# Reordering the state-space preparation of a two-layer block: partial sums first, B and C expanded early, softplus in halves, first phase and swap early

**Profile.** How to read it: one execution, slowest core, us unless ns; L and a number is a source line. 1 busy time by engine, 2 the same in 40 slices (tenths; PEclk the granted TensorE clock), 3 DMA queues, 4 the chain that set the end, 5 groups by cost and what they waited for, 6 DMA issues and landing times.

```text
span 1583.5 us, 39619 instructions
## 1 busy us (share of the span) xinstructions
PE 1345.4 (85%) x15816; PEld 800.9 (51%) x15816; DVE 1115.0 (70%) x1799; ACT 907.9 (57%) x1523; POOL 448.7 (28%) x421
## 2 busy tenths in 40 slices
PE   5688888898689999998846889888977999999994
PEld 3533332345366666665535333323444676666663
DVE  4677862445389999996565678632354999999937
ACT  3524457533478888884417244563344888888741
POOL 4799920231222222222124000002321222222201
PEclk9689999898689999999967799999987999999997
DMA  5000001300522222221010000000015222222200
GB/s 165 1 2 2 2 7 31 106 1 14 120 55 55 53 60 60 53 54 28 14 54 1 29 2 2 2 1 27 11 36 101 65 58 53 53 53 58 50 2 27
DMA packets 37614, 62.04 MB, mean 39 GB/s; under 512 B 15088, under 2 KB 25072, under 8 KB 36992
## 3 DMA queue, kind: packets, MB, share of 16 engines
q1 hardware_dynamic: 37216, 58.44, 15.4%
q10 hardware_dynamic: 288, 2.10, 0.3%
HBM read 19.75 MB, written 7.01 MB: 17 GB/s over the span
## 4 chain that ended last, share of the span: by engine, by line
PE 56%; issue 14%; DVE 13%; ACT 12%; DVEq 2%; POOL 2%; POOLq 1%; ACTq 1%
DVE region L1186 5%; PE PS L1530 4%; PE PS L1777 4%; PE PS L1640 4%; PE PS L1592 4%; PE PS L1652 4%; PE PS L1793 3%; PE PS L1762 3%; ACT L1018 3%; PE PS L1542 3%; PE PS L1810 2%; PE PS L1881 2%; PE PS L1572 2%; PE PS L1734 2%; PE PS L1685 2%
## 5 line engine op out<-in xcount | busy, mean ns | idle before, releaser
L795 POOL TENSOR_TENSOR region<-region 128x1024 f32<-128x1024 f32 x64 | 153.1, 2393 | 490.1 <-DVE region L1327 490.1
L890 ACT ACTIVATE region<-PS 128x512 f32<-128x512 f32 x288 | 165.1, 599 | 128.1 <-PE PS L1592 86.6
L1186 DVE TENSOR_REDUCE region<-PS 128x1 f32<-128x512 f32 (+3 forms) x304 | 180.8, 654 | 73.6 <-PE PS L1545 40.4
L1777 PEld LDWEIGHTS PS<-region 64*64 64x64 f32 x4096 | 136.5, 135 | 39.5 <-issue 39.5
L1777 PE MATMUL PS<-region 64*64 64x64 f32 x4096 | 154.1, 223 | 0.0
L1542 PE MATMUL PS<-region 96*128 96x512 bf16 (+3 forms) x384 | 117.1, 357 | 26.8 <-DVE region L1186 19.3
L1592 PE MATMUL PS<-region 99*128 99x512 bf16 x288 | 112.1, 410 | 20.1 <-ACT region L890 19.2
L1332 DVE TENSOR_TENSOR region<-region 128x1024 f32<-128x1024 f32 x64 | 117.4, 1834 | 0.1
L723 POOL TENSOR_TENSOR coef<-var,power 128x4 f32<-128x4 f32 (+2 forms) x16 | 16.2, 1011 | 333.3 <-DVEq L1103 333.3
L1010 ACT COPY region<-PS 128x512 f32<-128x512 f32 x128 | 74.8, 585 | 60.5 <-PE PS L1762 60.2
L996 ACT ACT_TABLE_LOAD x60 | 77.0, 1283 | 50.8 <-PE PS L1737 35.4
(11 more groups left out here) (260 smaller groups left out, 2999.6 us busy)
## 6 DMA issues: line engine op xcount, KB each, us to landing
region<-region SPq DMA_DIRECT2D x256, 128.0 KB, 2.3
region<-parts_scratch SPq DMA_DIRECT2D x8, 448.0 KB, 7.6
X<-in_L_attn_x_dram SPq DMA_DIRECT2D x2, 1024.0 KB, 5.5
region<-in_L_ffn_factors_dram SPq DMA_DIRECT2D x2, 1024.0 KB, 6.9
out_dram<-X SPq DMA_DIRECT2D x4, 512.0 KB, 2.9
parts_scratch<-region SPq DMA_DIRECT2D x2, 768.0 KB, 3.3
w_in_s<-in_L_attn_W_in_dram SPq DMA_DIRECT2D x1, 1216.0 KB, 7.7
region<-in_L_ffn_W_fc_dram SPq DMA_DIRECT2D x1, 1024.0 KB, 5.8
```

The lines of the kernel that those rows point to most:

```text
L795: nc.gpsimd.tensor_tensor(PB1[:, r], PB1[:, r], PB2, ALU.add).then_inc(s_bb, 1)
L890: nc.scalar.activation(PB[:, u % (2 * G0), :], PS[:, 2 + u % 2, :], ACT.Exp).then_inc(s_p, 1)
L1186: nc.vector.reduce_max(MB[:, h:h + nh, k0 // 4], src, AX).then_inc(s_smu, 1)
L1777: last = mm(PS[q, 2 + half, (i % 4) * P + 64 * c:(i % 4) * P + 64 * c + 64], PB1[q, r, t], PC1[q, r, t], start=True, stop=True, tile_posit ...
```

**Timings so far.**

| | us |
|---|---|
| median of 3 runs | 1589.98 |
| lowest and highest | 1587.69, 1592.98 |
| the profiled execution: its time | 1585.28 |
| its span | 1583.5 |
| PE busy in the span | 1345.4 |
| DVE busy | 1115.0 |
| ACT busy | 907.9 |

**Computes.**

```python
zxbcdt = x @ W_in
xs, Braw, Craw, dt_raw = ...             # 512, 64, 64 and 64 columns
dt = jax.nn.softplus(dt_raw + dt_bias)
a = jnp.exp(-jnp.exp(A_log) * dt)
Bh = jnp.repeat(_rms(Braw), HEADS_PER_GROUP, axis=2) + B_bias    # 64 heads
Ch = jnp.repeat(_rms(Craw), HEADS_PER_GROUP, axis=2) + C_bias
phi = jnp.cumsum(dt, axis=1)[..., None] * rope_freqs
Bh, Ch = _rope(Bh, phi), _rope(Ch, phi)
# h = a_t * h + u_t * b_t ;  y = h . c_t   over 1024 tokens
```

**Change tried.** The work is the same; what moves is order, and one piece changes its engine.

1. Buffers of the preparation lie elsewhere in the same arena, so that `T1`, `T2`, `XV` and the preparation's tiles no longer overlap where the new order uses both. The tiles of the loop keep their places.
2. The dt addition, Abs, Exp, the squares of B and C, the reciprocal root on POOL and `BN` go by halves of four tiles. The first halves of the addition and the squares stand ahead of the last wait of the previous normalisation. `BN` of the first half stands before dt is written, that of the second after it, both ahead of the scan.
3. DVE makes the three parts of the sums (`s_lp`) directly behind the scan, and takes over `LQ` from POOL, with a copy in the place of a multiplication by one.
4. PE spreads B and C of seven tiles before the decays, and ACT copies them in between; the eighth tile and x of tiles 6 and 7 go behind the first phase. Only two projections of x remain behind the turn of dt.
5. The first phase waits no longer for `s_tkc` and `XV`, and the first swap no longer for `s_prep`. `XW` is made for six tiles before and for two behind the products of slot 0.
6. SP issues the first swap ahead of the loads of `NL`, and the 28 other rows of `MV` behind them. PE asks for these rows in slot 1 instead of slot 0.

```diff
+                load_rows(0, 1, s_mv0)
                 sp.wait_ge(s_lq, b + 1)
                 sp.dma_start(sources_d, LQ[64:128]).then_inc(s_lqs, 16)
+                swap(0, 0)
...
-                sp.wait_ge(s_prep, b + 1)
-                swap(0, 0)
+                load_rows(1, PAIRS // 4, s_mv)
                 swap(1, 1)
...
-                root(b, "bc", rstd, 0, 2 * NT)
-
-                pool.wait_ge(s_lp, b + 1)
-                nc.gpsimd.tensor_tensor(LQ[64:128, 0], LS[64:128], onesc[64:128].to_broadcast([HEADS, T]), ALU.mult)
-                pool.drain()
-                nc.gpsimd.tensor_tensor(LS[64:128], LS[64:128], LQ[64:128, 0], ALU.subtract)
-                pool.drain()
-                nc.gpsimd.tensor_copy(LQ[64:128, 1], LS[64:128])
-                pool.drain()
-                nc.gpsimd.tensor_tensor(LQ[64:128, 2], LS[64:128], LQ[64:128, 1], ALU.subtract).then_inc(s_lq, 1)
-
+                for g in range(2):
+                    root(b, f"bc_{g}", rstd, NT * g, NT * g + NT)
```

ACT, from the second half of the inputs to the first slot:

```diff
-                act.wait_ge(s_ab, b + 1)
-                nc.scalar.activation(DTE, DTA, ACT.Abs)
-                act.drain()
-                nc.scalar.activation(DTE, DTE, ACT.Exp, scale=-1.0)
+                    act.wait_ge(s_ab, 2 * b + g + 1)
+                    nc.scalar.activation(DTE[:, w], DTA[:, w], ACT.Abs)
+                    act.drain()
+                    nc.scalar.activation(DTE[:, w], DTE[:, w], ACT.Exp, scale=-1.0)
+                    if g == 0:
+                        for i in range(2):
+                            copy_x(i)
                 act.drain()
                 nc.scalar.activation(DTE, DTE, ACT.Ln, bias=1.0).then_inc(s_lg, 1)
-                for i in range(3):
+                for i in (2, 3):
                     copy_x(i)
+                copy_x(4)
                 act.wait_ge(s_cum, b + 1)
...
-                for i in range(3, NT):
-                    copy_x(i)
+                copy_x(5)
+                for i in range(4):
+                    copy_bc(i)
+                act.wait_ge(s_sc, b + 1)
+                nc.scalar.activation(ELH[64:128], LH[64:128], ACT.Exp)
+                for i in range(4, NT - 1):
+                    copy_bc(i)
                 act.wait_ge(s_lh, b + 1)
-                nc.scalar.activation(ELH[64:128], LH[64:128], ACT.Exp)
                 nc.scalar.activation(WH[64:128], WH[64:128], ACT.Exp).then_inc(s_eh, 1)
...
                 act.wait_ge(s_tk, b + 1)
-                nc.scalar.copy(ELT, PS[:, 1, :].rearrange("p (t h) -> p t h", t=NT))
-                nc.scalar.activation(CD, PS[:, 3, :].rearrange("p (r k) -> p r k", r=PAIRS), ACT.Exp)
-                nc.scalar.copy(WT, PS[:, 2, :].rearrange("p (t h) -> p t h", t=NT)).then_inc(s_tkc, 1)
+                nc.scalar.copy(ELT, PS[:, 4, :].rearrange("p (t h) -> p t h", t=NT))
+                nc.scalar.copy(WT, PS[:, 2, :].rearrange("p (t h) -> p t h", t=NT))
+                nc.scalar.activation(CD, PS[:, 3, :].rearrange("p (r k) -> p r k", r=PAIRS), ACT.Exp).then_inc(s_tkc, 1)
...
-                for k in range(2):
-                    sines(k, k)
+                sines(0, 0)
+                copy_bc(NT - 1)
+                for i in (6, 7):
+                    copy_x(i)
+                sines(1, 1)
```

DVE, the new functions' order and the two ends of the preparation:

```diff
+                def bc_normalized(g):
+
+                    w, v = slice(4 * g, 4 * g + 4), slice(NT * g, NT * g + NT)
+                    dve.wait_ge(s_rt, rooted(b, f"bc_{g}"))
+                    nc.vector.tensor_tensor(BN[:, w].rearrange("p t (w n) -> p t w n", w=2),
...
+                def steps_twice(g):
+
+                    w = slice(4 * g, 4 * g + 4)
+                    for c in range(2):
+                        last = nc.vector.scalar_tensor_tensor(DT[:, w, c], DTA[:, w], 1e-30, DTE[:, w], ALU.max, ALU.add)
+                    last.then_inc(s_dt, 1)
...
+                    if half == 1:
+                        step_inputs(0)
+                        squares(0)
                     normalized(b, f"ss_{half}", X, lo, hi)
...
+                bc_mean_square(0)
+                step_inputs(1)
+                squares(1)
+                bc_mean_square(1)
+                bc_normalized(0)
                 dve.wait_ge(s_lg, b + 1)
...
+                steps_twice(0)
+                steps_twice(1)
+                bc_normalized(1)
...
+                nc.vector.tensor_scalar(LH, CUM, rate[:], None, ALU.mult).then_inc(s_sc, 1)
                 dve.drain()
+                nc.vector.tensor_copy(LP[:, 0], LH)
...
+                nc.vector.tensor_tensor(LP[:, 2], LRES, LP[:, 1], ALU.subtract).then_inc(s_lp, 1)
...
-                nc.vector.tensor_copy(LP[:, 0], LH)
-                nc.vector.memset(PS[:, 5, :], 0.0)
...
+                nc.vector.tensor_copy(LQ[64:128, 0], LS[64:128])
                 dve.drain()
...
+                nc.vector.tensor_tensor(LQ[64:128, 2], LS[64:128], LQ[64:128, 1], ALU.subtract).then_inc(s_lq, 1)
+                nc.vector.memset(PS[:, 5, :], 0.0)
...
-                nc.vector.tensor_tensor(XW.rearrange("p t (h d) -> p (t h) d", d=HD), XS.rearrange("p t (h d) -> p (t h) d", d=HD),
-                                        WT.rearrange("p t h -> p (t h)").unsqueeze(2).to_broadcast([P, NT * HEADS, HD]),
-                                        ALU.mult).then_inc(s_prep, 1)
+                weighted(0, 6)
...
+                        if first and k == 0:
+                            dve.wait_ge(s_xv, (b + 1) * NT)
                         products(n, k)
-                        if not (first and k == 0):
+                        if first and k == 0:
+                            weighted(6, NT).then_inc(s_prep, 1)
+                        else:
                             mixing(n - 1, k + 3)
```

PE:

```diff
-                        pe.wait_ge(s_xc, b * NT + i - 3)
+                        pe.wait_ge(s_xc, b * NT + i - 1)
...
-                for i in range(3, NT):
-                    project_x(i)
-                pe.wait_ge(s_xc, (b + 1) * NT)
-                pe.wait_ge(s_bd, b + 1)
-                for i in range(NT):
...
+                def expand(i):
+
+                    pe.wait_ge(s_bd, 2 * b + i // 4 + 1)
                     pe.wait_ge(s_xv, b * NT + max(i - 1, 0))
...
+                for g in range(2):
+                    transpose_input(b, 2, 4 * g, 4 * g + 4)
...
+                    for i in range(2 * g, 2 * g + 2):
+                        project_x(i)
                 pe.wait_ge(s_w, 16 * NLOAD)
+                for i in range(NT):
+                    if i % 4 == 0:
+                        pe.wait_ge(s_dt, 2 * b + i // 4 + 1)
...
+                for i in (4, 5):
+                    project_x(i)
+                for i in range(NT - 1):
+                    expand(i)
                 pe.wait_ge(s_eh, b + 1)
-                for k, src in ((1, ELH), (2, WH)):
+                pe.wait_ge(s_xc, b * NT + 6)
...
-                pe.wait_ge(s_tkc, b + 1)
-                pe.wait_ge(s_xv, (b + 1) * NT)
...
-                        if first and k == 0:
+                        if first and k == 1:
...
-                for k in range(3):
-                    if k:
-
-                        pe.wait_ge(s_t1, b * PAIRS + k)
+                phases(0, 0)
+                expand(NT - 1)
+                for i in (6, 7):
+                    if i == 6:
+                        pe.wait_ge(s_tkc, b + 1)
+                    project_x(i)
+                for k in (1, 2):
+                    pe.wait_ge(s_t1, b * PAIRS + k)
                     phases(0, k)
+                pe.wait_ge(s_xv, (b + 1) * NT)
```

117 lines of the change are left out of this document (63 added, 54 removed).

**Effect.** New time over old: 0.9877, so faster.

The changed kernel takes 1566.28 us (median of 4 runs, 1559.94 to 1572.69), the kernel before 1588.84 us in the same comparison (4 runs, 1584.67 to 1592.98). The ratio is 0.9877, 95% interval 0.9841 to 0.9912: 22.6 us faster. The forecast was 1561.5 us. The profiled execution of the changed kernel took 1572.69 us, with a span of 1570.9, the slowest of its four, and that of before 1585.28.

A forecast was written before the change was run, and what follows sets the result against it. PE (262 of 274 us) and DVE (265) fill the loop, so only the time until it runs was counted. Gains of 16.6 and 11.9 us by slot 2, together 28.5, gave 1561.5 us against the median, range 1554 to 1567.

The forecast's parts named there:

- Softplus and `BN` by halves: Start of preparation: halved work starts the scan 5.6 us after the dt addition instead of 8.4; half of `BN` costs 0.69.
- Parts first: DVE behind the scan: parts of the sums ready at +12.9, `MV`'s first rows at about +20, ahead of the phase (+22).
- B and C early: PE and ACT before the decays: second exponential ends at +19.0, decays at +22.0, and the 3.72 us issue stall goes.
- First phase and swap: Before slot 0: sines end at +26.7, swap takes 4.28 us, first product of slot 0 (P) at +31.0.
- Where the second swap stands: SP's queue: second swap waits behind `NL` and the 28 rows, landing at P+15.5; slot 1 had started at P+8.5.
- Rival A: Second swap isn't held by the big loads: slot 1 at P+8.5, 4.0 us more gain a batch, 1553.5 us; chance 0.17.
- Slot 1 to slot 2: From slot 1 to slot 2: 7.8 us instead of 10.75, as PE is ahead and DVE's idle waits go.
- Sum at slot 2: Slot 2 starts at P+23.3, +54.3 after the dt addition; gains 16.6 us in first batch, 11.9 in second.
- The loop: The 29 slots: loop code left alone, so 9.45 us a slot and 274 us stay, whatever stands ahead.
- Rival C: Loop locks into a slower pace as engines start in another relation: 10.75 us a slot, 75 us lost, 1637; chance 0.04.
- Rival B: PE waits for its code behind the big loads, in phases or slot 0: nothing to 3.72 us a batch, 1569; chance 0.15.
- Rival D: Loop is held by something that doesn't start earlier, so no gain: time stays at 1590 us; chance 0.02.

The follow-up runs named there:

- the second comparison: Kernel before and changed kernel both run again, unaltered: changed 1565.9 us, before 1582.26 us, ratio 0.9908.
- the last run: Changed kernel with second swap ahead of the 28 rows' loads, six tiny DVE instructions, B and C tiles 4 to 6 behind first phase: 1551.89 us, ratio 0.9792.

**Why the prediction was right, and where its terms were off.**

The sign, the main mechanism and the order of the waits came as forecast, and the time lies 4.8 us above the forecast, inside its range of 1554 to 1567. Some of that is luck. The forecast gain is 28.5 us; the medians give 22.6 and, in the second comparison, 16.4, and the profiles 19.9. From the 1589.98 us of before, 19.9 less would be 1570.1, outside the range. The larger terms that were off all erred to the same side. Step by step:

1. *Softplus and `BN` by halves.* Scan at +5.6 forecast, +5.54 measured; the loss ahead of the mark was put at 0.4 and nothing, and is 0.26 and 0.23; a half of `BN` took 0.74 and 0.68 against the 0.69 assumed. That `BN` alone costs what a two-input operation of its size costs is shown by the run with POOL idle (1.23 against 2.96). The Trainium skill, "SBUF — State Buffer", Who interferes with whom, calls it an exclusive lock on the port pair that DVE and GpSimd share; the same lock shows where nobody had looked for it, in POOL's addition of slot 0 (4.40 against 2.36).
2. *Parts first.* `s_lp` at +12.9 forecast, +12.8 measured. The rows were put at "about +20", 2 us ahead of the phase; by the run with the parts late and the last run they come at +21.8 at the latest, +19.5 or earlier at best. From the store to the loads it took 4.3 us instead of 3.3, and SP needed 2.28 us to issue three loads instead of 1.26; both vary from one execution to another (3.3 to 5.4 us, and 1.26 to 2.44). It cost nothing that shows, but the slack was thinner than it read, and the last sentence of the prediction, by which every later step hangs on the decays, names only one of two conditions.
3. *B and C early.* The second exponential ends at +19.3 (forecast +19.0): PE waited 1.88 us for ACT to come back from the first exponential, then ACT 0.80 us for PE, as there are two banks. Decays at +21.8 (+22.0). But the credit that the prediction gave this step was wrong: it treats the tiles' early place as the gain, and the run with all of them late is hardly slower at slot 0 and faster at slot 2. What had to go from the path was B and C ahead of the phase. Putting them in front of the decays is one way, putting them behind the phase one that is as good or better.
4. *First phase and swap.* Sines end at +26.4 in the first batch (+26.7 forecast). From there to slot 0 it took 5.2 us instead of the 4.28 of before, of which SP needed 2.75 for its four issues. In the second batch the swap took 4.4, but the sines ended at +27.7, as PE did the decays at the low clock (1.97 us for the turns instead of 1.20; the phase ran at the low clock in both batches, as forecast). Slot 0 at +31.6 and +32.1 instead of +31.0: its two terms were off by 0.6 to 1.1 together. The step itself is worth 4 to 6 us a batch, by the run that undid it.
5. *Where the second swap stands.* P+15.5 forecast, P+16.0 and P+16.25 measured, and P+9.53 with the swap ahead. This was the term with the most argument behind it, and the one that cost the change most. Rival A falls with it; even issued ahead, the swap gave slot 1 at P+9.53 and not at its P+8.5, since POOL's addition then runs beside `XW`.
6. *Slot 1 to slot 2.* 7.8 forecast, 8.62 and 8.82 measured. DVE hardly waited (0.23 and 0.42 us), as expected, but L1383 took 1.87 us beside POOL instead of 1.22. The term was mis-sized by 0.8 to 1.0 a batch.
7. *Sum at slot 2.* +54.3 forecast, +56.2 and +57.2 measured. The gain of the preparation is 23.6 us instead of 28.5.
8. *The loop.* "The change leaves the loop's code alone", at 274 us. It took 276.1 and 275.8. The step that failed is the conclusion from the same code to the same time, and from slot 2 as the mark of the pace: 3.7 us in all. 2.2 of them are the slots with the jump, which the place of DVE's loop, or something else that idle instructions ahead of it alter, sets. The other 1.5 lie between slot 2 and slot 3, and go when the second swap stands ahead of the loads. Rival C named a change from 274 as its mark. Its mechanism, another relation of the engines, is there for that one slot, but it does not last: from slot 3 on, the kernel before with idle instructions has the relation of before and the jumps of after.

Terms 4, 5 and 6 take 4.8 us, the loss ahead of the marks 0.1 more than forecast, and term 8 3.7: 28.5 less these is 19.9, between the 22.6 and 16.4 by which the medians of the two comparisons differ. Rival B (PE waits for its code behind the big loads) falls: PE shows no such wait in the changed kernel, though DMA was full from 414.6 to 431.0:

```profile
414.60:431.00 16.40, 9.71 (x105) 5.90 (x104) 7.14 (x6) 9.21 (x15) 4.40 (x1) 0.79 1.17 188
```

The third column from the end is the clock's, 0.79 on average, then the DMA share (over 1 where packets overlap) and GB/s. The stall of before also went in the run that took work from POOL, where the loads of the 28 rows stay ahead. What ended it there is not shown, nor does any run show that it was code that PE waited for. Rival D falls by the time.

**What to carry to other kernels.**

When work is moved off a path, ask which of the places off the path is the best one; early is only one of them, and here late was as good or better. A DMA queue is an engine's program like any other: list what is queued ahead of each small transfer that someone waits for, and put the bulk behind it. And when a loop's code is unchanged but its pace isn't, look first at which slots are slower: here one was late by the preparation, and the rest were the jumps. For those, insert instructions that do nothing in front of it before looking for a cause in the change.

**What the runs showed of the hardware that I had not expected.**

- Instructions that do nothing, ahead of a loop in DVE's program, change what its jump costs: 10.40, 10.53, 10.55 or 10.63 us for the same slot, and 0.3 us more for the first jump in one position. The idle time stands by issue at or near the jump (0.36 us in the kernel before, 0.43 and 0.51 in the changed one, in the rows above). Over the five jumps a batch, and with the other slot that sometimes grows, that is 1.2 to 3.2 us of 1570. The place of the loop in the program is the likely cause.
- POOL's addition grows from 2.36 to 3.38 and 4.40 us with one and two two-input operations of DVE back to back beside it: in these rows it got its turn only when DVE had no such operation at hand.
- The first swap, the same four transfers in all, took 4.2 us from its first issue to the product in both runs of the kernel before, 6.5 in the second batch of the same kernel with eighteen idle instructions, 6.9 and 7.0 with POOL's work on DVE, and 4.3 to 6.6 in the new orders. What makes the difference was not tried.
